# One resident copy of x, its block-diagonal form made by GpSimd in two rounds of eight groups

**Trace summary.** The page is one execution under the profiler, slowest core; times in us unless marked ns, Lnnn a source line. Parts: engine busy times, 40 slices in busy tenths (PEclk is TensorE's granted clock), DMA queues, the critical chain, the costliest instruction groups (busy, mean ns, idle before and its releaser), DMA issues.

```text
span 170.2 us, 3203 instructions
## 1 busy us (share of the span) xinstructions
PE 155.8 (92%) x1372; PEld 123.5 (73%) x1372; DVE 66.8 (39%) x125; ACT 56.1 (33%) x93; POOL 13.3 (8%) x19
## 2 busy tenths in 40 slices
PE   6999999999402999999999999999999999999992
PEld 5643445999302999943588888999999998888881
DVE  0919400570007829189999000057585800000000
ACT  3266666665400255610000000075665561000001
POOL 8104000000002020020003000000202000000000
PEclk9999999999955599999999999999999999999999
DMA  4997999699579989668194000001233006819001
GB/s 169 347 362 186 236 274 330 188 344 373 159 245 266 303 265 322 213 131 204 46 353 132 0 4 0 0 0 56 75 90 99 0 4 131 196 42 364 10 0 62
DMA packets 17454, 28.00 MB, mean 165 GB/s; under 512 B 1504, under 2 KB 9952, under 8 KB 16992
## 3 DMA queue, kind: packets, MB, share of 16 engines
q1 hardware_dynamic: 17440, 27.79, 53.7%
HBM read 17.30 MB, written 10.49 MB: 163 GB/s over the span
## 4 chain that ended last, share of the span: by engine, by line
PE 81%; SPq 9%; DMA 6%; issue 2%; ACT 0%; POOL 0%; POOLq 0%
PE acc_ps L651 16%; PE t_ps L616 15%; PE acc_ps L655 8%; PE t_ps L626 7%; PE te_ps L640 6%; PE acc_ps L665 4%; SPq L229 4%; PE t_ps L576 3%; PE t_ps L592 3%; PE acc_ps L552 3%; PE t_ps L559 3%; DMA xb<-x_dims 2%; PE t_ps L597 2%; PE acc_ps L662 2%; PE t_ps L584 2%; SPq L235 2%
## 5 line engine op out<-in xcount | busy, mean ns | idle before, releaser
L616 PE MATMUL t_ps<-xb,z 128*128 128x128 f32 x256 | 34.3, 290 | 9.8 <-issue 9.8
L616 PEld LDWEIGHTS t_ps<-xb,z 128*128 128x128 f32 x256 | 31.6, 200 | 12.9 <-issue 12.5
L488 ACT ACTIVATE t<-t_ps 128x512 f32<-128x512 f32 x32 | 19.1, 597 | 59.8 <-PE t_ps L616 59.8
L405 DVE TENSOR_TENSOR z<-x 128x384 f32<-128x384 f32 x16 | 8.9, 555 | 64.2 <-PE t_ps L628 34.6
L651 PE MATMUL acc_ps<-t,v 128*128 128x256 f32 x128 | 28.2, 381 | 0.0
L651 PEld LDWEIGHTS acc_ps<-t,v 128*128 128x128 f32 x128 | 24.2, 190 | 4.2 <-issue 1.0
L418 DVE TENSOR_TENSOR z<-x 128x1024 f32<-128x1024 f32 x16 | 19.4, 1212 | 0.0
L628 PE MATMUL t_ps<-xb,z 128*64 128x64 f32 x256 | 19.1, 231 | 0.0
L626 PE MATMUL t_ps<-xb,z 128*64 128x64 f32 x256 | 19.1, 231 | 0.0
L626 PEld LDWEIGHTS t_ps<-xb,z 128*64 128x64 f32 x256 | 16.9, 143 | 2.0 <-issue 0.2
L338 POOL COPY xe<-x 128x512 f32<-128x512 f32 x8 | 8.8, 1096 | 116.6 <-DMA xb<-x_dims 116.6
(11 more groups left out here) (71 smaller groups left out, 125.4 us busy)
## 6 DMA issues: line engine op xcount, KB each, us to landing
d_te<-te SPq DMA_DIRECT2D x4, 768.0 KB, 8.1
w_sb<-w SPq DMA_DIRECT2D x8, 256.0 KB, 5.2
x<-x_dims SPq DMA_DIRECT2D x8, 256.0 KB, 4.8
xb<-x_dims SPq DMA_DIRECT2D x32, 64.0 KB, 3.9
v<-d_row SPq DMA_DIRECT2D x1, 2048.0 KB, 8.6
gram<-d_te SPq DMA_DIRECT2D x2, 1024.0 KB, 6.0
d_row<-te SPq DMA_DIRECT2D x4, 256.0 KB, 3.3
d_flip<-te SPq DMA_DIRECT2D x4, 256.0 KB, 3.2
```

The source lines that it names most:

```text
L488: act.activation(t1[:, :, at:at + QUAD_B], t1_ps[quad % 3][:, :].rearrange("p (b h) -> p h b", h=FIELDS), ACT.Copy).then_inc(t1_copied, 1)
L616: last = pe.matmul(t1_ps[quad % 3][:, i * P:(i + 1) * P], z1[r][:, g, :], xb[u % 2][:, :, first + g, :], start=True, stop=True)
```

**Old kernel.**

| what | value |
|---|---|
| time, median of 3 (range) | 172.73 us (171.92 to 175.0) |
| the profiled execution: its time, its span | 171.94 us, 170.2 us |
| PE busy, share of the span | 155.8 us, 92% |
| PEld / DVE / ACT / POOL busy | 123.5 / 66.8 / 56.1 / 13.3 us |
| longest wait of PE (before a L616 matmul) | 9.8 us, once |
| granted clock of PE, 47 to 55 us / 55 to 80 us | 0.50 / 0.90 |
| DVE, mean of one: L405, L413, L418 | 0.555, 0.679, 1.212 us |
| DVE, one undisturbed: L409, L422 | 0.28, 0.38 us |
| POOL copy x to xe, 512 columns, L338, mean | 1.096 us |
| DMA bytes of the whole kernel, rate | 28.00 MB, 165 GB/s |

**Reference program.**

```python
def reference(r_inputs, L0_rec_W0, L0_rec_W1):      # (512, 32, 32), (1024, 128), (4096, 128), float32
    def _L0_rec_ref(inputs, W0, W1):
        b, n, k = inputs.shape
        x = inputs
        res = []
        for W in (W0, W1):
            prev = x.shape[1]
            z = jnp.einsum('bhd,bmd->bhmd', inputs, x).reshape(b, n * prev, k)
            x = jnp.einsum('bpd,pj->bjd', z, W)
            res.append(x)
        return jnp.sum(jnp.concatenate(res, axis=1), axis=-1)      # (512, 256)
    return _L0_rec_ref(r_inputs, L0_rec_W0, L0_rec_W1)
```

**Modification.** All of x (64 groups, 2 MB) is loaded into one tensor in four DMAs of four octets each. The xb loads are gone: before each octet, GpSimd multiplies its x columns, broadcast over the four blocks, by a 128x4 mask of ones and zeros (own_rows, set once by VectorE), which writes the whole block-diagonal tile of 1024 columns; the copy into xe follows, also by octet. xb and xe are two buffers of one octet each. The loads of parts 2 and 3 of x stand in the queue behind those of v1, v2, the flips and w_rows, and load_flips1 moves ahead of load_extra. The source of the zeros for the flips, and where moved_e lies, change as well.

```diff
-UNIT = 2
-UNITS = OCTS // UNIT
-UNIT_GROUPS = UNIT * OCT
+X_PARTS = 4
+PART_OCTS = OCTS // X_PARTS
...
-        x = [sb(f"x{r}", [P, UNIT_GROUPS, FIELDS]) for r in range(2)]
-        xe = [sb(f"xe{r}", [P, UNIT_GROUPS, X_COLS]) for r in range(2)]
-        xb = [sb(f"xb{r}", [P, GROUP_B, UNIT_GROUPS, FIELDS]) for r in range(2)]
+        x = sb("x", [P, OCTS * OCT, FIELDS])
+        xe = [sb(f"xe{r}", [P, OCT, X_COLS]) for r in range(2)]
+        xb = [sb(f"xb{r}", [P, GROUP_B, OCT, FIELDS]) for r in range(2)]
...
-        moved_e = sb("moved_e", [P, SLOTS_EACH, J])
...
+        moved_e = w_cross[:, 0:HALF, :].rearrange("p v h -> p (v h)").rearrange("p (k j) -> p k j", j=J)
...
+        own_rows = sb("own_rows", [P, GROUP_B])
...
-        x_loaded = [sem(f"x_loaded{r}") for r in range(2)]
+        x_loaded = [sem(f"x_loaded{n}") for n in range(X_PARTS)]
...
-            def load_x(u):
-                r = u % 2
-                if u >= 2:
-                    sp.wait_ge(te_done, UNIT * (u - 1))
-                    sp.wait_ge(xe_copied, u - 1)
-                else:
-                    sp.wait_ge(xb_cleared, u + 1)
-                cols = slice(u * UNIT_GROUPS * FIELDS, (u + 1) * UNIT_GROUPS * FIELDS)
-                sp.dma_start(x[r][:, :, :].rearrange("p g f -> p (g f)"), x_dims[:, cols]).then_inc(x_loaded[r], 16)
-                for b in range(GROUP_B):
-                    rows = slice(b * DIMS, (b + 1) * DIMS)
-                    sp.dma_start(xb[r][rows, b, :, :].rearrange("p g f -> p (g f)"), x_dims[rows, cols])\
-                        .then_inc(x_loaded[r], 16)
+            def load_x(n):
+                groups = slice(n * PART_OCTS * OCT, (n + 1) * PART_OCTS * OCT)
+                cols = slice(groups.start * FIELDS, groups.stop * FIELDS)
+                sp.dma_start(x[:, groups, :].rearrange("p g f -> p (g f)"), x_dims[:, cols]).then_inc(x_loaded[n], 16)
...
             def clear_flips():
-                sp.wait_ge(xb_cleared, 1)
-                zeros = xb[0][0:FIELDS, 1:3, :, :].rearrange("p b g f -> p (b g f)").rearrange("p (n j) -> p n j", j=J)
+                sp.wait_ge(zeros_made, 1)
+                zeros = out_sb[0:FIELDS, :, :].rearrange("p k b -> p (k b)").rearrange("p (n j) -> p n j", j=J)
                 for r in (3, 6):
-                    sp.dma_start(near_flips[:, :, r * J:(r + 1) * J], zeros).then_inc(flips_cleared, 16)
+                    for n in range(2):
+                        half = slice(n * 4, (n + 1) * 4)
+                        sp.dma_start(near_flips[:, half, r * J:(r + 1) * J], zeros).then_inc(flips_cleared, 16)
...
             store_extra()
+            load_flips1()
             load_extra()
-            load_x(2)
-            load_flips1()
-            load_x(3)
             load_rows2()
             load_flips2()
             sp.dma_start(w_rows_sb[:, :, :].rearrange("p k j -> p (k j)"), w0_rows).then_inc(w_rows_loaded, 16)
-            load_x(4)
+            for n in range(2, X_PARTS):
+                load_x(n)
             store_te(0)
-            for u in range(5, UNITS):
-                load_x(u)
             store_out(0)
...
-            for r in range(2):
-                pool.memset(xb[r][:, :, :, :], 0.0).then_inc(xb_cleared, 1)
-            for u in range(UNITS):
-                pool.wait_ge(x_loaded[u % 2], 16 * X_LOADS * (u // 2 + 1))
-                if u >= 2:
-                    pool.wait_ge(te_done, UNIT * (u - 1))
-                pool.tensor_copy(xe[u % 2][:, :, 0:FIELDS], x[u % 2][:, :, :]).then_inc(xe_copied, 1)
+            for o in range(OCTS):
+                r = o % 2
+                groups = slice(o * OCT, (o + 1) * OCT)
+                if o % PART_OCTS == 0:
+                    pool.wait_ge(x_loaded[o // PART_OCTS], 16)
+                if o == 0:
+                    pool.wait_ge(own_rows_made, 2)
+                if o >= 2:
+                    pool.wait_ge(te_done, o - 1)
+                xs = x[:, groups, :].rearrange("p g f -> p (g f)")
+                shape = [P, GROUP_B, OCT * FIELDS]
+                pool.tensor_tensor(xb[r][:, :, :, :].rearrange("p b g f -> p b (g f)"), xs.unsqueeze(1).broadcast_to(shape),
+                                   own_rows[:, :].unsqueeze(2).broadcast_to(shape), ALU.mult).then_inc(xb_made, 1)
+                pool.tensor_copy(xe[r][:, :, 0:FIELDS], x[:, groups, :]).then_inc(xe_copied, 1)
...
+            def mark_own_rows():
+                dve.memset(own_rows[:, :], 0.0).then_inc(own_rows_made, 1)
+                dve.wait_ge(own_rows_made, 1)
+                for b in range(GROUP_B):
+                    last = dve.memset(own_rows[b * DIMS:(b + 1) * DIMS, b:b + 1], 1.0)
+                last.then_inc(own_rows_made, 1)
...
             def products(o):
-                u, r = o // UNIT, o % 2
-                groups = slice((o % UNIT) * OCT, (o % UNIT + 1) * OCT)
-                xs = x[u % 2][:, groups, :].rearrange("p g f -> p (g f)")
-                if o % UNIT == 0:
-                    dve.wait_ge(x_loaded[u % 2], 16 * X_LOADS * (u // 2 + 1))
+                r = o % 2
+                xs = x[:, o * OCT:(o + 1) * OCT, :].rearrange("p g f -> p (g f)")
+                if o % PART_OCTS == 0:
+                    dve.wait_ge(x_loaded[o // PART_OCTS], 16)
                 if o >= 2:
                     dve.wait_ge(t1_done, 2 * (o - 1))
...
                 corners = xs.rearrange("p (g n i) -> p g i n", g=OCT, i=4)[:, :, 0:4:3, :]
-                dve.tensor_tensor(xe[u % 2][:, groups, FIELDS:X_COLS].rearrange("p g (c n) -> p g c n", c=2),
+                if o >= 2:
+                    dve.wait_ge(te_done, o - 1)
+                dve.tensor_tensor(xe[r][:, :, FIELDS:X_COLS].rearrange("p g (c n) -> p g c n", c=2),
                                   corners, corners, ALU.mult).then_inc(ze_made, 1)
...
             def cubes(o):
-                u, r = o // UNIT, o % 2
-                first = (o % UNIT) * OCT
-                if o % UNIT == 0:
-                    pe.wait_ge(x_loaded[u % 2], 16 * X_LOADS * (u // 2 + 1))
+                r = o % 2
+                pe.wait_ge(xb_made, o + 1)
                 pe.wait_ge(z1_made, Z1_OPS * (o + 1))
...
-                        last = pe.matmul(t1_ps[quad % 3][:, i * P:(i + 1) * P], z1[r][:, g, :], xb[u % 2][:, :, first + g, :],
+                        last = pe.matmul(t1_ps[quad % 3][:, i * P:(i + 1) * P], z1[r][:, g, :], xb[r][:, :, g, :],
...
                 pe.wait_ge(ze_made, o + 1)
-                pe.wait_ge(xe_copied, u + 1)
+                pe.wait_ge(xe_copied, o + 1)
...
```

More of the change, by code:

```diff
@@ L43, with resident_kernel @@
 HJ = FIELDS * J
-def early_kernel(nc, x_dims, w0_turned, w0_rows, w1, out):
+def resident_kernel(nc, x_dims, w0_turned, w0_rows, w1, out):
     with ExitStack() as ctx:
@@ L107, in early_kernel @@
         w_rows_loaded = sem("w_rows_loaded")
-        x_loaded = [sem(f"x_loaded{r}") for r in range(2)]
+        x_loaded = [sem(f"x_loaded{n}") for n in range(X_PARTS)]
         zeros_made = sem("zeros_made")
         w_cross_cleared = sem("w_cross_cleared")
-        xb_cleared = sem("xb_cleared")
+        own_rows_made = sem("own_rows_made")
         w_cross_made = sem("w_cross_made")
@@ L149, in early_kernel @@
         xe_copied = sem("xe_copied")
-        X_LOADS = 1 + GROUP_B
+        xb_made = sem("xb_made")
         Z1_OPS = 3
@@ L241, in load_extra @@
                              d_extra.rearrange("e (s k) j -> (e s) (k j)", s=SLOT_GROUPS)).then_inc(ve_loaded, 16)
-                sp.dma_start(moved_e[:, :, :].rearrange("p h j -> p (h j)"),
+                sp.dma_start(moved_e.rearrange("p h j -> p (h j)"),
                              d_square.rearrange("c n (s k) j -> (c n s) (k j)", s=SLOT_GROUPS)).then_inc(ve_loaded, 16)
@@ L253, in load_flips1 @@
                 sp.wait_ge(far_stored, 16 * PIECES)
-                sp.wait_ge(flips_cleared, 16 * 2)
+                sp.wait_ge(flips_cleared, 16 * 4)
                 sp.dma_start(flip1[:, :, :], d_flip1.rearrange("h r j -> r h j")).then_inc(moved1_loaded, 16)
@@ L426, in add_extra @@
                 dve.wait_ge(ve_loaded, 16 * 2)
-                dve.tensor_tensor(ve[:, :, :], ve[:, :, :], moved_e[:, :, :], ALU.add).then_inc(ve_added, 1)
+                dve.tensor_tensor(ve[:, :, :], ve[:, :, :], moved_e, ALU.add).then_inc(ve_added, 1)
             def v_piece(n, flipped):
@@ L445, in add_flipped @@
                 dve.tensor_tensor(v_piece(n, False), v_piece(n, False), v_piece(n, True), ALU.add).then_inc(v_added, 1)
+            mark_own_rows()
             cross_weights()
@@ L625, in cubes @@
                     cols = slice(g * 64, (g + 1) * 64)
-                    pe.matmul(t2_ps[r][0:64, cols], z2[r][:, g, 0:64], xb[u % 2][:, :, first + g, HALF:FIELDS],
+                    pe.matmul(t2_ps[r][0:64, cols], z2[r][:, g, 0:64], xb[r][:, :, g, HALF:FIELDS],
                               start=True, stop=True, tile_position=(0, 0))
```

(8 more changed lines are left out.)

**Estimate beforehand.** TensorE was taken to bound the kernel, busy 155.8 of 170.2 us. The sum was 172.7 - 6 (first half) + 6.5 (second half) = 173 us; predicted 173.0 us, range 163 to 183.

**After the run.** Change in run time: +3.2%.

The changed kernel takes 177.44 us (median of 4, 176.98 to 178.37) beside 173.5 us of the kernel before (median of 4, 171.92 to 175.0): ratio 1.032, 95% interval 1.028 to 1.036, slower. The profiled execution took 178.37 us, its span is 176.3 us (before: 170.2). It is the slowest of its four, and the execution profiled before the change, at 171.94 us, is among the fastest of its kernel; so the 6.1 us between the two spans are more than the 3.9 us between the medians.

A forecast was written before the change was run, and what follows sets the result against it.

The forecast's parts named there:

- minus 6 us in the first half: Octets 4 to 7: first half ends near 66.5 us, 6 us earlier than before, despite 6 to 7 us of TensorE waiting.
- plus 6.5 in the second: Second half, which had no waits before: loses 6 to 7 us to TensorE waiting, entered in the sum as 6.5.
- one real hole: TensorE before octet 4: a 9.8 us wait for the third unit of x, the only real hole.
- octets 4 to 7 could follow octet 3: First half, x resident: octets 4 to 7 end at 60.2 us instead of 72.74, at most 12.5 us to gain.
- the clock is low behind the hole: TensorE after the wait before octet 4: the clock stands at 0.50 for a while.
- GpSimd and VectorE take turns when both read: Work per octet: a 512-column GpSimd copy shows 1.01 us, about 0.47 its own; VectorE's next product takes 0.70 instead of 0.28.
- an octet costs 5.5 us in turns: Each octet: mask product 2.2 us, copy 0.25 and VectorE's products about 3.0 make 5.5 us, against TensorE's 3.94.
- the lead of two octets: Start of each half: two octets prepared ahead cover part of the debt, leaving 6 to 7 us of TensorE waiting.
- the strongest way to the faster side: GpSimd's work per octet: a 1.2 us mask product, or reading freely beside VectorE, ends the kernel at 162 us.

**Why the prediction came out near, and where it was wrong.**

The change made the kernel slower, 1.032 times its time before (1.028 to 1.036): the gain that was to come in the first half did not come, and the second half lost 3.4 us. First, the 9.8 us in which TensorE waited before octet 4 did not go, but moved to octet 5 (an octet is 32 batch rows): with x resident, VectorE ran on to its addition for ve, a small part of the combined weights, which stands before the products of octet 5, and waited there 11.5 us for a load that the change had put behind the 2 MB load of flips, the turned copies of v1. TensorE waited 12.4 us, and in the profiled execution the first half ended 2.7 us later than before (with the fills named below, where the loads stood in the same order, only 0.2 us later). With that addition moved behind the others, TensorE's wait fell to 0.45 us; with only the two loads back in their old order, the kernel took 173.7 us and was level with the kernel before. Second, GpSimd's masked product and VectorE's products read in turns, which made octets 8 to 15 take 34.7 us instead of 31.3. With two fills of the same length that read nothing in its place, they took 31.3 us. With the fills and the old order of loads together the kernel took 167.1 us, 0.962 of the time before, though 4.3 us of wait before octet 5 were left.

The forecast was 173 us with a range of 163 to 183, as a sum of minus 6 us in the first half and plus 6.5 in the second: no change, with a chance of 0.34 for the slower kernel that came.

- That TensorE bounds the kernel, with one real hole: right. It is busy for 156.3 us after and 155.8 before.
- That with x resident octets 4 to 7 could follow octet 3 and end at 60.2 us, since the loads of the turned weights should land in time: this step failed. It asked when x arrives and when the v loads are needed by output(0), and not what stands in VectorE's own program between the products of octets 4 and 5. Octet 4 did follow at once (44.36 us); octet 5 did not. Before the change the same addition cost nothing, since VectorE reached it at 55.4 us, when its loads were in. In place of minus 6 us came plus 2.7 in the profiled execution.
- That the clock is low behind the hole: so in both kernels. After the change TensorE stood still from 48.6 to 60.9 us; the granted clock was 0.50, the lower of its two levels (1.2 GHz), from 55 to 64 us, and the octet behind the hole took 6.7 us (60.94 to 67.59) instead of 3.94. Before the change it took as much (54.19 to 60.93), so the clock is no part of the difference.
- That GpSimd and VectorE take turns when both read: right in kind, shown by the fills. The Trainium skill, "SBUF — State Buffer", section "Who interferes with whom", says that a VectorE instruction with two SBUF inputs contends with a GpSimd instruction that reads SBUF and not with one that only writes; the trace agrees on both, with 1.78 us for the 1024-column product beside the masked product and 1.22 us beside fills.
- That an octet costs 5.5 us in turns and each half loses 6 to 7 us to them: mis-sized. The six octets 10 to 15 were prepared in 28.0 us (115.20 to 143.19), 4.7 each. The masked product takes 1.8 to 1.9 us of its own (1.89 with VectorE standing still) and not 2.2, and VectorE's five products follow each other in 2.7 to 2.8 us and not 3.0; only the copy of 256 columns was longer, 0.40 us and not 0.25. The loss was 3.4 us in the second half, and 3.3 us in the first once the addition was late and the long hole gone (19.0 us for octets 4 to 7 instead of 15.8). That the lead of two octets covers part of the debt was right: in the second half octets 8 to 11 kept the pace of 3.9 us, and TensorE waited only at octets 13 and 15.
- That the second half of x, whose loads stand at the end of the queue, becomes the next limit once the hole is gone was not seen either. With the addition late, its first part landed at 65.7 us and held VectorE for 7.8 us; so the 12 us that the hole gave up brought output(0) forward by only 6.8 (86.11 to 79.33).
- That GpSimd reading beside VectorE without turns would end the kernel at 162 us, the strongest way to the faster side: the fills come nearest to that case, and with them alone the kernel took 173.1 us, since the hole stayed. This figure rested on the same failed step, that octets 4 to 7 could follow octet 3.

The time fell into the range by luck in part, because two errors partly cancelled: in the profiled execution the first half was 8.7 us worse than forecast (plus 2.7 against minus 6) and the second 3.1 us better (3.4 against 6.5).

**What to carry to other kernels.**

When data is made to arrive earlier, walk through the program of each engine that uses it up to the next instruction that waits for something else: an engine works in order, and work for another stage, put where it once cost nothing, becomes the new hole. A swap of two loads in a full queue is a change of its own (putting this one back was worth 3.7 us by the medians); ask who needs each of them first. Before giving GpSimd work that reads SBUF, add its time to that of VectorE's two-input instructions, and compare the sum, not each, with the pace of TensorE: here 1.9, 0.4 and 2.7 us against 3.94.

**What the runs showed of the hardware.**

- Turns do not simply go to whoever has waited longest. A masked product that could start at 137.33 us, by the profile, while VectorE was in its 1024-column product, let this and six more VectorE instructions pass at full speed and took 5.52 us; TensorE waited 1.7 us for it. The same happened with the addition late (5.52 us, at 54.10 and again at 130.56) and with the loads put back (5.53 us). In like positions at 44.41 and 127.86 us it got in after one instruction (2.74 and 2.73 us). What decides is open.
- VectorE, when it is second, waits out GpSimd's whole instruction, whatever its own size: the 128-column product of 0.28 us took up to 2.00 us, and the squares of 0.38 us 2.08.
- The DMA issued right behind the 2 MB load of flips took 4.89 us to issue instead of about 0.4, whichever it was: ve with the change, the load of v2 with the loads put back (5.87 us), and x in the kernel before (6.91 us). This does not show that the flips are the cause. Right behind the load of v1, also 2 MB, the next issue took 1.1 us in the kernel before, and 2.5 us later, at 33.39 us, a store far from any load of flips took 5.67 us to issue there. What holds an issue is open. SyncE issues nothing else meanwhile, so a load wanted soon is better placed ahead of this place in the queue than behind it.
